# One sigmoid over two PSUM banks for z and n in a GRU recurrence

**Profiler page.** The page is one execution under the profiler, slowest core; times in us unless marked ns, Lnnn a source line. Parts: engine busy times, 40 slices in busy tenths (PEclk is TensorE's granted clock), DMA queues, the critical chain, the costliest instruction groups (busy, mean ns, idle before and its releaser), DMA issues.

```text
span 583.6 us, 24261 instructions
## 1 busy us (share of the span) xinstructions
PE 459.2 (79%) x9741; PEld 369.0 (63%) x9741; DVE 439.4 (75%) x2309; ACT 307.4 (53%) x1572; POOL 88.0 (15%) x194
## 2 busy tenths in 40 slices
PE   2000775755879999999999999999999999977762
PEld 2000564544669878867876887788678778866541
DVE  4999989998887688668758866875886687557543
ACT  4269886663456355545644554564455456444423
POOL 2040000010030006003200500320050032002002
PEclk9555556555655555555555555555555555555557
DMA  8404100000000000000000000000000000000000
GB/s 301 168 1 146 71 2 1 3 1 1 3 3 3 3 3 4 3 13 3 4 3 12 4 3 11 4 3 3 12 3 4 12 4 3 4 12 3 4 11 9
DMA packets 8329, 12.58 MB, mean 22 GB/s; under 512 B 764, under 2 KB 6936, under 8 KB 8216
## 3 DMA queue, kind: packets, MB, share of 16 engines
q1 hardware_dynamic: 8072, 10.50, 5.3%
q10 hardware_dynamic: 144, 0.52, 0.2%
HBM read 9.98 MB, written 1.05 MB: 19 GB/s over the span
## 4 chain that ended last, share of the span: by engine, by line
PE 67%; DVE 18%; ACT 8%; issue 4%; DMA 1%; POOL 1%; SPq 0%; POOLq 0%; DVEq 0%; ACTq 0%
PE pk L924 38%; PE psA L827 8%; PE psA L766 7%; PE psA L695 4%; DVE hpart L1380 3%; PE psB L801 2%; PE psB L699 2%; ACT cnt_sb L507 2%; PE psB L884 1%; ACT rrow L627 1%; DVE pk L1375 1%; ACT wq L498 1%; PE psB L792 1%; ACT zrow L629 1%; DVE mxa L1050 1%
## 5 line engine op out<-in xcount | busy, mean ns | idle before, releaser
L924 PE MATMUL pk<-hpart,whi 128*128 128x4 f16 (+1 forms) x5120 | 226.9, 167 | 0.0
L924 PE MATMUL pk<-hpart,wlo 128*128 128x4 f16 x3072 | 186.9, 168 | 24.3 <-DVE hpart L1380 19.2
L924 PEld LDWEIGHTS pk<-hpart,wlo 128*128 128x128 f16 x3072 | 142.6, 105 | 92.1 <-DVE hpart L1380 89.5
L924 PEld LDWEIGHTS pk<-hpart,whi 128*128 128x128 f16 x5120 | 195.7, 103 | 0.0
L627 ACT ACTIVATE rrow<-pk 128x8 f32<-128x8 f32 x256 | 46.3, 181 | 138.0 <-PE pk L924 136.2
L1375 DVE TENSOR_TENSOR_SCAN pk<-rrow,pk 128x24 f32<-128x24 f32 x256 | 54.2, 212 | 70.2 <-ACT rrow L627 58.6
L629 ACT ACTIVATE zrow<-pk 128x8 f32<-128x8 f32 x256 | 46.1, 180 | 63.0 <-PE pk L924 63.0
L1380 DVE TENSOR_TENSOR_SCAN hpart<-zrow,pk 128x24 f16<-128x24 f32 x256 | 52.1, 203 | 30.3 <-ACT pk L631 29.6
L695 PE MATMUL psA<-onesb,hit 128*128 128x1 bf16 x512 | 30.1, 169 | 45.9 <-DVE hit L1096 45.8
L827 PE MATMUL psA<-x1buf,wih 128*128 128x128 f32 x184 | 64.2, 459 | 0.5 <-DVE x1buf L1415 0.5
L695 PEld LDWEIGHTS psA<-onesb,hit 128*128 128x128 bf16 x512 | 23.5, 107 | 51.0 <-issue 43.5
(11 more groups left out here) (244 smaller groups left out, 751.5 us busy)
## 6 DMA issues: line engine op xcount, KB each, us to landing
w_g<-in_L_ffn_w_gate_dram SPq DMA_DIRECT2D x2, 1024.0 KB, 6.2
w_u<-in_L_ffn_w_up_dram SPq DMA_DIRECT2D x2, 1024.0 KB, 7.4
w_d<-in_L_ffn_w_down_dram SPq DMA_DIRECT2D x2, 1024.0 KB, 8.0
xs<-in_x_dram SPq DMA_DIRECT2D x4, 256.0 KB, 6.1
out_dram<-res SPq DMA_DIRECT2D x32, 32.0 KB, 1.6
whh<-in_L_cond_W_hh_dram SPq DMA_DIRECT2D x1, 768.0 KB, 9.7
wih<-in_L_cond_W_ih_dram SPq DMA_DIRECT2D x1, 768.0 KB, 10.9
cond_bc<-in_cond_dram ACTq DMA_DIRECT2D x1, 512.0 KB, 4.8
```

Source lines behind the costliest of these rows:

```text
L924: mm = nc.tensor.matmul(o, lhsT, rhs, start=False, stop=(last is not None and k == KC - 1), skip_group_check=True)
```

**Old kernel.**

| | before |
|---|---|
| median of 3 runs | 584.49 us (582.68 to 585.27) |
| the profiled execution's own time | 585.28 us |
| its span in the profile | 583.6 us |
| TensorE busy | 459.2 us (79%) |
| VectorE busy | 439.4 us (75%) |
| ScalarE busy | 307.4 us (53%) |
| GpSimd busy | 88.0 us (15%) |

**Computes.**

```python
def cell(h, x):
    gi = x @ W_ih + b_ih
    gh = h @ W_hh + b_hh
    i_r, i_z, i_n = jnp.split(gi, 3, axis=-1)
    h_r, h_z, h_n = jnp.split(gh, 3, axis=-1)
    r = jax.nn.sigmoid(i_r + h_r)
    z = jax.nn.sigmoid(i_z + h_z)
    n = jnp.tanh(i_n + r * h_n)
    h_new = (1.0 - z) * n + z * h
    return (h_new, h_new)
...
x = x + _L0_ffn_ref(_L0_cond_ref(fside_BxSx1_0, cond_2048[:, None, :], x, 2560), L0_ffn_w_gate, L0_ffn_w_up, L0_ffn_w_down)
x = x + _L1_ffn_ref(_L1_cond_ref(cond_2048, x, L1_cond_W_ih, L1_cond_W_hh, L1_cond_b_ih, L1_cond_b_hh), L1_ffn_w_gate, L1_ffn_w_up, L1_ffn_w_down, L1_ffn_ln_weight)
```

**Patch.** The tanh is written as 2 sigmoid(2x) - 1, so that z and n go through one sigmoid with one scale. To have a single scale, the z columns of the recurrent weights, of its bias and of its input share are multiplied by -0.5 in the setup, and the sigmoid runs with twice the scale. z's sums and n's inputs now stand at the same columns of two PSUM banks, and in two sets for even and odd steps; z's input share goes to SBUF beside n's and is copied to PSUM with n's once a step, in one copy of 128x48 instead of 128x24. One semaphore is raised by z's last matmul and by the first scan, and the sigmoid waits for both. The second scan takes n's sigmoid from the row of z and the constants from the row of the old state, so that VectorE's update of one element of that row is a subtraction of two tensors instead of a scaling by -1.

```diff
-        gin = sb("gin", [P, 2, STEPS, GC, 3], F32)
+        gin = sb("gin", [P, 2, STEPS, 2, GC, 3], F32)
...
-        pk = [psum(f"pk{n}", 512) for n in range(4)]
+        pk_all = psum("pk", 2048)
+        pk = [pk_all[:, 512 * n:512 * n + 512] for n in range(4)]
...
-        ps_r, ps_z, ps_n, ps_row = pk
+        ps_r, ps_row, ps_n, ps_z = pk
...
+        pk_banks = pk_all[:, :].rearrange("p (n c) -> p n c", n=4)
+        odd = [slice(3 * GC * a, 3 * GC * a + 3 * GC) for a in range(2)]
+        n_and_z = [pk_banks[:, 1::2, odd[a]][:, :, 2::3] for a in range(2)]
+        nz_share = [pk_banks[:, 2:4, odd[a]] for a in range(2)]
         hrow = ps_row[:, 384:432].rearrange("p (a g e) -> p a g e", a=2, e=3)
-        npre = ps_row[:, 432:456].rearrange("p (g e) -> p g e", e=3)
+        npre = [ps_row[:, odd[a]] for a in range(2)]
...
-                nc.gpsimd.memset(gin[:, par, :, :, 1], 0.0).then_inc(ginit, 1)
+                nc.gpsimd.memset(gin[:, par, :, 0, :, 1], 0.0).then_inc(ginit, 1)
+                nc.gpsimd.memset(gin[:, par, :, 1, :, 0:2], 0.0).then_inc(ginit, 1)
...
-                    if gate == 1:
-                        if nblk == 0:
-                            act.wait_ge(acc_ok, 2)
-                        half = ps_z[:, STEPS * GC * npar:STEPS * GC * (npar + 1)]
-                        dst = half.rearrange("p (u c b) -> p c b u", c=KC, b=B)[:, c]
-                    else:
-                        dst = gin[:, npar, :, B * c:B * c + B, 2].rearrange("p u b -> p b u")
+                    dst = gin[:, npar, :, int(gate == 1), B * c:B * c + B, 2].rearrange("p u b -> p b u")
...
                 act.wait_ge(r_ps, t + 1)
                 nc.scalar.activation(rrow[:, :, 2], ps_r[:, gate_cols(par, u)], ACT.Sigmoid, scale=inv_s).then_inc(r_ok, 1)
-                act.wait_ge(z_ps, t + 1)
-                nc.scalar.activation(zrow[:, :, 2], ps_z[:, gate_cols(par, u)], ACT.Sigmoid, scale=neg_s).then_inc(z_ok, 1)
-                act.wait_ge(npre_ok, t + 1)
-                nc.scalar.activation(hrow[:, u % 2, :, 0], npre[:, :, 2], ACT.Tanh, scale=inv_s).then_inc(tanh_ok, 1)
+                act.wait_ge(nz_in, 2 * t + 2)
+                nc.scalar.activation(zrow[:, :, 1:3].rearrange("p g e -> p e g"), n_and_z[u % 2], ACT.Sigmoid,
+                                     scale=two_s).then_inc(nz_ok, 1)
...
-                nc.scalar.copy(ps_n[:, 0:3 * GC], gin[:, par, u].rearrange("p g e -> p (g e)")).then_inc(ncopy_ok, 1)
+                nc.scalar.copy(nz_share[u % 2], gin[:, par, u].rearrange("p a g e -> p a (g e)")).then_inc(ncopy_ok, 1)
...
+            act.wait_ge(gi_ok, 4)
+            nc.scalar.copy(nz_share[0][:, 1], gin[:, 0, 0, 1].rearrange("p g e -> p (g e)")).then_inc(zfirst_ok, 1)
...
-                product(1, whi, 1, hp, at, z_ps)
+                product(1, wlo, 0, hp, at, odd_t)
+                product(1, whi, 0, hp, at, odd_t)
+                product(1, whi, 1, hp, at, odd_t, nz_in)
...
-            v.tensor_scalar(flat(whs[:, :, :]), flat(whh[:, :, :]), gsc[:, 0:1], None, ALU.mult).then_inc(whs_ok, 1)
+            three, three_s = (t[:, :, :].rearrange("p c (g m) -> p c g m", g=3) for t in (whh, whs))
+            v.tensor_scalar(three_s[:, :, 0::2], three[:, :, 0::2], gsc[:, 0:1], None, ALU.mult).then_inc(whs_ok, 1)
+            v.tensor_scalar(three_s[:, :, 1], three[:, :, 1], gsc[:, 0:1], -0.5, ALU.mult, ALU.mult).then_inc(whs_ok, 1)
...
-                    v.tensor_tensor_scan(flat(npre[:, :, :]), flat(rrow[:, :, :]), ps_n[:, 0:3 * GC], 0.0,
-                                         ALU.mult, ALU.add).then_inc(npre_ok, 1)
+                    v.tensor_tensor_scan(npre[u % 2], flat(rrow[:, :, :]), ps_n[:, odd[u % 2]], 0.0,
+                                         ALU.mult, ALU.add).then_inc(nz_in, 1)
                     dve_slot(u, True, blk, par, ffn0, ffn1)
 
-                    dve.wait_ge(tanh_ok, t + 1)
+                    dve.wait_ge(nz_ok, t + 1)
...
-                    v.tensor_scalar(hnew[:, :, 1], hnew[:, :, 2], -1.0, None, ALU.mult).then_inc(hneg_ok, 1)
+                    v.tensor_tensor(hnew[:, :, 1], negsc[:, :], hnew[:, :, 2], ALU.subtract).then_inc(hneg_ok, 1)
```

More of the change, by code:

```diff
@@ L140, in adaln_ffn_d2 @@
         gsc = sb("gsc", [P, 2], F32)
-        gs = sb("gs", [P, 3], F32)
+        gs = sb("gs", [P, 4], F32)
+        negsc = sb("negsc", [P, GC], F32)
         whs = whh
@@ L222, in adaln_ffn_d2 @@
         gi_ps, gi_ok, acc_ok = (sem(n) for n in ("gi_ps", "gi_ok", "acc_ok"))
-        r_ps, z_ps, n_ps, r_ok, z_ok, npre_ok, tanh_ok, hhi_ok, h32_ok, hlo_ok = (
-            sem(n) for n in ("r_ps", "z_ps", "n_ps", "r_ok", "z_ok", "npre_ok", "tanh_ok", "hhi_ok", "h32_ok", "hlo_ok"))
+        r_ps, nz_in, n_ps, r_ok, nz_ok, hhi_ok, h32_ok, hlo_ok = (
+            sem(n) for n in ("r_ps", "nz_in", "n_ps", "r_ok", "nz_ok", "hhi_ok", "h32_ok", "hlo_ok"))
         wsum_ok, wtot_ps, wmean_ok, wsc_ok, w1m_ok, w1q_ok, w1t_ps, w1t_ok = (
@@ L236, in adaln_ffn_d2 @@
         grow_ok, zpad_ok, ncopy_ok = sem("grow_ok"), sem("zpad_ok"), sem("ncopy_ok")
+        zfirst_ok = sem("zfirst_ok")
         wnd_ok, wnu_ok = sem("wnd_ok"), sem("wnu_ok")
@@ L385, in n_bias @@
             def n_bias(par):
-                pool.wait_ge(biasS_ok, 2)
-                nc.gpsimd.memset(gin[:, par, :, :, 1], 0.0).then_inc(ginit, 1)
+                pool.wait_ge(biasS_ok, 3)
+                nc.gpsimd.memset(gin[:, par, :, 0, :, 1], 0.0).then_inc(ginit, 1)
+                nc.gpsimd.memset(gin[:, par, :, 1, :, 0:2], 0.0).then_inc(ginit, 1)
                 for c in range(KC):
-                    nc.gpsimd.tensor_copy(gin[:, par, :, B * c:B * c + B, 0],
+                    nc.gpsimd.tensor_copy(gin[:, par, :, 0, B * c:B * c + B, 0],
                                           biasS[:, 6 + c:7 + c].unsqueeze(2).broadcast_to([P, STEPS, B])).then_inc(ginit, 1)
@@ L543, in _ @@
                 weight_copy(2, c, 1 + 2 * (c % 2))
-            inv_s, neg_s = act.alloc_register("inv_s"), act.alloc_register("neg_s")
+            inv_s, two_s = act.alloc_register("inv_s"), act.alloc_register("two_s")
             def act_gi(u, nblk, npar):
@@ L553, in act_gi @@
                     if nblk == 0 and j == 0:
-                        act.wait_ge(biasS_ok, 2)
-                    if gate == 1:
-                        if nblk == 0:
-                            act.wait_ge(acc_ok, 2)
-                        half = ps_z[:, STEPS * GC * npar:STEPS * GC * (npar + 1)]
-                        dst = half.rearrange("p (u c b) -> p c b u", c=KC, b=B)[:, c]
-                    else:
-                        dst = gin[:, npar, :, B * c:B * c + B, 2].rearrange("p u b -> p b u")
+                        act.wait_ge(biasS_ok, 3)
+                    dst = gin[:, npar, :, int(gate == 1), B * c:B * c + B, 2].rearrange("p u b -> p b u")
                     nc.scalar.activation(dst, gi_at(nblk, j).rearrange("p (b u) -> p b u", b=B),
-                                         ACT.Identity, bias=biasS[:, m:m + 1], scale=gs[:, 0:1]).then_inc(gi_ok, 1)
+                                         ACT.Identity, bias=biasS[:, m:m + 1], scale=gs[:, 3:4] if gate == 1 else gs[:, 0:1]).then_inc(gi_ok, 1)
             def act_ffn0(u, tile):
@@ L641, in act_block @@
                     elif ffn0:
-                        act.wait_ge(gi_ok, blk * 4 + 6)
+                        act.wait_ge(gi_ok, blk * 4 + 8)
                         if not ffn1:
-                            act.wait_ge(ginit, 6)
+                            act.wait_ge(ginit, 8)
                         n_share(1 - par, 0)
@@ L658, in _ @@
                 nc.scalar.activation((sig0, sig)[half][:, :], (psA_bank, psB_bank)[half][0], ACT.Sigmoid).then_inc(sig0_ok, 1)
-            act.wait_ge(whs_ok, 1)
+            act.wait_ge(whs_ok, 2)
             nc.scalar.copy(whi[:, :, :], whs[:, :, :]).then_inc(whi_ok, 1)
@@ L663, in _ @@
             act.reg_load(inv_s, gs[0:1, 1:2].bitcast(I32))
-            act.reg_load(neg_s, gs[0:1, 2:3].bitcast(I32))
+            act.reg_load(two_s, gs[0:1, 2:3].bitcast(I32))
             act_ffn0(14, 0)
@@ L668, in _ @@
             act_gi(23, 0, 0)
-            act.wait_ge(ginit, 3)
+            act.wait_ge(ginit, 4)
             act.wait_ge(gi_ok, 2)
             act.wait_ge(acc_ok, 3)
-            n_share(0, 0)
+            nc.scalar.copy(nz_share[0][:, 0], gin[:, 0, 0, 0].rearrange("p g e -> p (g e)")).then_inc(ncopy_ok, 1)
             act_gi(28, 0, 0)
             act_gi(30, 0, 0)
+            act.wait_ge(gi_ok, 4)
+            nc.scalar.copy(nz_share[0][:, 1], gin[:, 0, 0, 1].rearrange("p g e -> p (g e)")).then_inc(zfirst_ok, 1)
             act_block(0, 0, True, False)
@@ L899, in pe_w1, with accumulate_r, accumulate_share, product @@
                     mask_transpose(1, u - (STEPS - B))
-            n_out4 = ps_n[:, 0:3 * GC].rearrange("p (c b s) -> p c b s", c=KC, s=3)
-            def accumulate(gate):
```

(59 more changed lines are left out.)

**After the run.** New time over old: 0.9948, so faster.

The changed kernel took 581.2 us (median of 4 runs, 580.66 to 582.16), the kernel before 584.61 us beside it: a ratio of 0.9948, 95% interval 0.9928 to 0.9968, so 3.4 us or half a per cent faster. The span of the profiled execution is 580.4 us (583.6 before).

The account below looks back on a forecast made before the run. The prediction took the recurrence, 256 steps through TensorE, ScalarE and VectorE, as the bound: 108 steps x 0.05 us = 5.4 us saved, less about 1 us, near 4.5 us, so 580 us, range 571 to 586.

Parts of the forecast that it names:

- Which wait ends last: Before the second scan: merging saves about 0.07 us between activation starts, but the sigmoid then waits for n's scan, ready about 350.75.
- The size in one step: 0.05 us: Recurrence step where ScalarE ends last: 0.05 us saved, with 0.03 us of hand-over and perhaps 0.01 us for the wider sigmoid.
- How many steps gain: 108: Second scan on VectorE: waits for the tanh in about 108 steps (29.6 us at 0.27 us a wait); others gain nothing.
- The sum: Whole run: 108 x 0.05 = 5.4 us saved, less about 1 us of added cost, near 4.5 us.
- the prediction's classes: Chances for the whole kernel's time: faster by over 0.5% 0.57, within 0.5% 0.33, slower 0.10.
- About 1 us for setup and VectorE's subtraction: Split weight scaling, two more fills, a first copy for z, and subtraction instead of scaling: about 1 us lost.
- The way to the other side: n's scan last in most steps; wider sigmoid and copy add 0.02 us each, 5 us, to 589.5 us; slower: 0.10.

**Why the prediction was right in its time and wrong in two of its terms.**

The main cause of the measured 3.4 us: z's sigmoid, which stood ahead of the tanh on ScalarE and itself waited for z's last matmul, held the tanh back by about 0.04 us in nearly every step, and the merging takes that away; then n's scan on VectorE (the one that multiplies r into n) ends the wait, and the merged sigmoid takes longer than the tanh, so that only about 0.02 us a step are left. In steps without long side work on VectorE (a piece of the feed-forward layers put between its two scans), the last activation starts 0.465 us after r's sigmoid instead of 0.506, and from its start to the second scan, which makes the new state, it takes 0.225 us instead of 0.208: 0.041 - 0.017 = 0.024 us gained. Over all 255 steps the way from r's sigmoid to the second scan falls from 0.720 to 0.701 us, 0.019 x 255 = 4.8 us; 1.4 us are given back between the first weight load and the next r's sigmoid (0.636 to 0.641 us). That leaves 3.4 us; the spans of the profiled executions from which these stretches are read differ by 3.2 us.

That the merging makes the gain, and not the layout: with the sigmoid taken apart again and all else kept, the kernel took 585.6 us, 1.4 us more than the kernel before (584.19 us beside it). That n's scan is what is left in the wait: with four of z's twelve matmuls left out of the changed kernel, its sigmoid still started 0.465 us after r's; with n left out of the sigmoid, so that it no longer waited for n's scan, it started at 0.428, and the kernel took 573.84 us. That z's place ahead of the tanh was what held the kernel before: with the same four matmuls left out of that kernel, so that z's sigmoid ran earlier, the tanh started 0.464 us after r's sigmoid instead of 0.504, and the kernel took 570.41 us.

Point by point:

- *Which wait ends last.* The prediction said that the two activations overlap, that the tanh starts 0.07 us behind z's sigmoid, that the merging can take off only that, and that n's scan then comes into the way. Right: the merged sigmoid waited for n's scan in 157 of 157 steps from 250 to 500 us. A whole activation of 0.18 us was never to be had.
- *The size in one step: 0.05 us.* Over-sized by a factor of two; it measured 0.024 us. n's scan let the sigmoid start at 0.465 us after r's, not at 0.45, and the longer activation cost 0.017 us, not 0.01. The mean activations show the second part. First the tanh in the kernel before without z's last four matmuls, where it starts 0.14 us behind z's sigmoid and not 0.07, then the sigmoids of r and of z with n in the changed kernel without the same four (page, part 5: busy, mean ns of one, idle before and its releaser):

```profile
L631 ACT ACTIVATE pk<-pk 128x8 f32<-128x8 f32 x256 | 41.5, 162 | 0.9 <-DVE pk L1374 0.9
```

```profile
L629 ACT ACTIVATE rrow<-pk 128x8 f32<-128x8 f32 x256 | 46.3, 181 | 129.9 <-PE pk L928 128.1
L631 ACT ACTIVATE zrow<-pk 128x16 f32<-128x16 f32 x256 | 49.2, 192 | 72.8 <-DVE pk L1381 72.8
```

With z out of the way the tanh of 8 columns takes 162 ns, close behind z's sigmoid 177, and the sigmoid of 16 columns 192 or 193, from one bank as from two. So with z out of the way, the tanh brings the second scan to 0.659 us after r's sigmoid and the merged sigmoid to 0.687 to 0.690. Only part of that is the width: r's sigmoid of 8 columns, which like the merged one writes to SBUF, takes 181 or 182 ns, 11 less than the 16 columns. The tanh differs by its function and by writing to PSUM; which of the two makes it shorter was not tested. The Trainium skill ("ScalarE: Activation LUTs", section "What ACT_TABLE_LOAD costs") gives 0.833 ns for a further column and an overlap of about 93 ns for activations back to back. By it, 8 more columns would be 7 ns as an estimate. The trace has 11 ns between the sigmoids of 8 and of 16 columns, and starts 0.07 us apart at 0.18 us each, an overlap of 0.11 us. The measured numbers decide.

- *How many steps gain: 108.* This step failed. The prediction took the number of waits listed for the second scan (63 in 250 us, 108 in the run) for the number of steps in which that scan waits for the tanh, and held that in the others VectorE's side work ends last and an earlier sigmoid gains nothing. In fact the second scan starts 0.03 to 0.04 us after the end of the tanh in 247 of 255 steps of the kernel before, and after the end of the merged sigmoid in 247 of the changed one. Steps with 0.35 to 0.55 us of side work between the scans gained too: from 0.712 to 0.697 us with the change, and to 0.664 us where z's four last matmuls were left out of the kernel before, beside 0.714, 0.690 and 0.659 us in the steps without. The reason is in the records of VectorE. One step with side work, before the change:

```profile
326.53 0.21 DVE L1375 TENSOR_TENSOR_SCAN pk<-rrow,pk 128x24 f32<-128x24 f32 x1 [0.44 <-ACT rrow L627]
326.65 0.41 DVE L1311 TENSOR_TENSOR w_u<-sig,psA 128x256 f32<-128x256 f32 x1
...
326.82 0.18 ACT L631 ACTIVATE pk<-pk 128x8 f32<-128x8 f32 x1
...
327.02 0.20 DVE L1380 TENSOR_TENSOR_SCAN hpart<-zrow,pk 128x24 f16<-128x24 f32 x1
327.14 0.18 DVE L1382 TENSOR_TENSOR_SCAN pk<-zrow,pk 128x24 f32<-128x24 f32 x1
```

Each record overlaps the next: two scans start 0.12 us apart with records of 0.20 us, and the side work's record ends at 327.06, after the scan behind it has started. The tanh ends at 327.00, and the scan starts 0.02 us behind it. So the scan was free to start earlier, and waited for the tanh, but the wait lies under the record of the instruction ahead and no idle time is listed; in 141 of the 256 steps the second scan starts before the record ahead of it has ended. Side work of 0.40 us let the scan start at 0.65 us after r's sigmoid as soon as the tanh came earlier. The Trainium skill ("Perfetto Trace Analysis", section "Optimizing Scalar/DVE Operations") says of the fixed access overhead of such an instruction that its profiled latency is about twice the time for which it keeps the engine busy, since the write acknowledgement overlaps with the next instruction; the trace agrees for the scans that records overlap (starts 0.12 us apart, records of 0.20 us).

- *The sum.* 108 steps x 0.05 us = 5.4 us were predicted for the path, and 255 x 0.019 = 4.8 us measured: too few steps and too much in each, and the two errors cancelled. That the predicted 580 us is so near is luck to that extent. The measured gain of 0.5% lies on the border between two of the prediction's classes, so the time does not tell them apart.
- *About 1 us for setup and VectorE's subtraction.* Not found as such. The first of the second scans starts at 148.41 us instead of 148.19, and at 147.15 to 148.11 us in the four other kernels, so that 0.2 us is no more than these differ; the subtraction's record is 162 ns and that of the scaling was 165. What was given back instead, 1.4 us, lies between the first weight load and r's sigmoid. About 0.6 us of it is behind steps 21 to 24 of the six middle blocks, where that stretch went from 0.632 to 0.656 us; it was 0.69 us where the state came earlier still (n left out of the sigmoid), and 0.627 us with z's four matmuls less on TensorE. There TensorE's work sets the time: these steps kept about 1.60 us from second scan to second scan, where most others fell from 1.593 to 1.572, and only with the four matmuls left out did they fall to 1.567 too. Over all steps, leaving out the four in the changed kernel took that stretch from 0.641 to 0.634 us, 1.5 to 1.8 of the 2.5 us that this gained by the times. So TensorE takes back the gain in a few steps, and hides none of it in the rest: the first weight load of a step follows the second scan by 0.24 to 0.26 us in 247 of 255 steps, before and after.
- *The way to the other side* (n's scan last in most steps, and wider instructions that lengthen the step to 589.5 us): half of it came true. n's scan is last in all steps, but not later than the tanh's old start, and the copy of 128x48 takes 214 ns instead of 191 without any engine listed as waiting for it.

Left open: the 1.4 us that the layout costs by the times. In the profiled executions the recurrence of the kernel with the sigmoid taken apart is 0.6 us longer than that of the kernel before, which two more stalls of 0.3 us on VectorE, told below, make up; the cause of the stalls was not tested, and the rest of the 1.4 us is seen in no trace.

**What to carry to other kernels.**

Merging two instructions that overlap on an engine gains the distance between their starts and not a duration; look up which input is due next, since that one, and the longer instruction, set what is left (here 0.024 of 0.07 us). Don't take the number of listed waits for the number of steps in which an engine waits: where records overlap, a short wait is hidden under the record of the instruction ahead, and what tells is the distance from the end of the instruction that is waited for to the start of the one that waits (here 0.03 to 0.04 us in 247 of 255 steps). If the earlier instruction can be moved off the wait instead of being merged into it, that can be worth more: with z's sum due about 0.1 us sooner, the unmerged form had its second scan 0.03 us ahead of the merged one. That was reached by leaving out four matmuls; an order of the full set of matmuls that does it was not tested.

**What the runs showed of the hardware.**

VectorE stands still for about 0.3 us in a few steps, in the same ones of every kernel with the same layout. One of them, in the changed kernel (timeline):

```profile
367.37 0.41 DVE L1245 TENSOR_TENSOR bigA<-bigA,psA 128x256 f32<-128x256 f32 x1
...
367.69 0.18 ACT L629 ACTIVATE rrow<-pk 128x8 f32<-128x8 f32 x1 [0.82 <-PE pk L928]
...
368.22 0.21 DVE L1382 TENSOR_TENSOR_SCAN pk<-rrow,pk 128x24 f32<-128x24 f32 x1 [0.45 <-ACT rrow L629]
```

n's scan starts 0.53 us after r's sigmoid instead of 0.22, though the sigmoid had ended at 367.87 and the side work at 367.78. It happens in steps 64, 93 and 225 of the kernel before, with all of z's matmuls or without four of them, and in steps 47, 121, 136, 208 and 240 of the three kernels with the new layout and an unchanged wait of the scans; with n's scan out of the wait, which adds a wait on VectorE, it happens in 56, 122 and 228. So it goes with the program and not with chance. The trace says where: counted through all of VectorE's records, waits included, these scans are numbers 1088, 1344 and 2496 in the kernel before and 960, 1600, 1728, 2368 and 2624 in the changed one, each 64 more than a multiple of 128. In all six kernels every first scan of a step with such a number has the stall, and no other has it. Why was not tested.
